# Gathers of the last pass add onto the x rows in place, in a graph network on one core

## The diff under test

Each gather is now an accumulating indirect DMA: its destination is the tile of x rows in `agg_t`, and the gathered row is added there (`compute_op=ALU.add`). VectorE's 79 additions and their semaphore go; the statistics wait for the gather itself. The last pass does not use the buffers `rows[:, 0..7]` any more. The wait for all x rows moves from VectorE to GpSimd, ahead of the first gather. A gather now waits for the landing of the gather eight before it.

```diff
@@ GpSimd
             def gather(t, n):
                 if t >= FS:
-                    pool.wait_ge(f_sum, t - FS + 1)
-                g.indirect_dma_start(out=rows[0:n, t % FS, :], out_offset=None, in_=hbuf[:, :],
-                                     in_offset=bass.IndirectOffsetOnAxis(ap=idx_f[0:n, t:t + 1], axis=0))\
-                 .then_inc(hf_in[t % FS], 16)
+                    pool.wait_ge(hf_in[t % FS], 16 * (t // FS))
+                g.indirect_dma_start(out=final_rows(t, n), out_offset=None, in_=hbuf[:, :],
+                                     in_offset=bass.IndirectOffsetOnAxis(ap=idx_f[0:n, t:t + 1], axis=0),
+                                     compute_op=ALU.add).then_inc(hf_in[t % FS], 16)
+
+            pool.wait_ge(x_in, 16 * (QUADS - 1 + FULL % GX + 1))
@@ VectorE
-            def add(t, n):
+            def spread(t, n):
                 dve.wait_ge(hf_in[t % FS], 16 * (t // FS + 1))
-                own = final_rows(t, n)
-                v.tensor_tensor(own, own, rows[0:n, t % FS, :], ALU.add).then_inc(f_sum, 1)
-
-            def spread(t, n):
-                dve.wait_ge(f_sum, t + 1)
                 v.bn_stats(f_stats[0:n, t % FS, :], final_rows(t, n)).then_inc(f_st, 1)
...
-            dve.wait_ge(x_in, 16 * (QUADS - 1 + FULL % GX + 1))
-            add(*TILES[0])
             for t, n in TILES:
-                if t < FULL:
-                    add(*TILES[t + 1])
                 if t > 0:
                     mean(*TILES[t - 1])
                 spread(t, n)
```

More of the change, by code:

```diff
@@ L302, in build @@
         hf_in = [sem(f"h_tile_in{k}") for k in range(FS)]
-        f_sum = sem("residual_added")
         f_st = sem("final_stats")
```

## What the kernel has to compute

```python
def layer(h, params):
    W, b, g, beta = params
    h = h * norm_out
    agg = segment_sum(h[src], dst, num_segments=n)   # 10000 edges
    agg = agg * norm_in
    out = layer_norm(agg @ W + b, g, beta)
    return gelu(out), None

h, _ = scan(layer, x, (Ws, bs, ln_g, ln_b))          # 8 layers
y = x + h
out = (y - mean(y)) / sqrt(var(y) + 1e-5)            # over the 512 columns
```

## The kernel as it stood

| what | us |
|---|---|
| profiled execution: own time | 1412.95 |
| its span in the profile | 1411.2 |
| first gather of the last pass begins | 1267.97 |
| VectorE busy, whole span | 886.0 |
| GpSimd busy, whole span | 840.8 |
| granted TensorE clock, whole span | 0.878 of full speed |

### One profiled run, no edit

One profiled execution on the slowest core, in us unless ns is written; L12 is line 12 of the kernel. 1 busy time (PEld: TensorE's weight loads), 2 busy tenths in 40 slices (PEclk: granted clock), 3 DMA queues, 4 the chain that ended last, 5 costly groups with the idle time before them and its releaser, 6 DMA issues.

```text
span 1411.2 us, 29463 instructions
## 1 busy us (share of the span) xinstructions
PE 1052.9 (75%) x6307; PEld 861.0 (61%) x6307; DVE 886.0 (63%) x2153; ACT 528.2 (37%) x853; POOL 840.8 (60%) x1023
## 2 busy tenths in 40 slices
PE   7896695886968968958958987899678899960000
PEld 7674244776757757857857866788577778850000
DVE  7766895573654745745744774377543367767786
ACT  5354402433324324333334333433244434432445
POOL 1577104566556555655655656656567656657885
PEclk9776598998989989989989998999899999995555
DMA  9700004426236145263265227612376595557998
GB/s 347 265 4 4 2 0 137 132 97 211 95 121 208 67 159 163 82 199 108 89 194 174 73 97 207 191 71 89 133 204 200 172 359 182 178 190 228 312 321 299
DMA packets 98039, 224.54 MB, mean 159 GB/s; under 512 B 14496, under 2 KB 14496, under 8 KB 97968
## 3 DMA queue, kind: packets, MB, share of 16 engines
q0 software_dynamic: 34432, 104.72, 25.8%
q1 hardware_dynamic: 57104, 107.19, 21.1%
q10 hardware_dynamic: 6432, 11.86, 2.3%
HBM read 137.91 MB, written 85.82 MB: 159 GB/s over the span
## 4 chain that ended last, share of the span: by engine, by line
PE 50%; DMA 15%; POOL 10%; issue 10%; DVE 8%; ACT 3%; DVEq 3%; POOLq 1%; ACTq 0%; SPq 0%
PE ps_y L1264 10%; PE ps_y L1269 10%; PE ps_y L1265 10%; DMA rows<-h_rows,slot 9%; PE ps_a L1235 8%; POOL rows L455 5%; DMA rows<-h_rows,idx_f 3%; POOL rows L506 3%; DMA h_rows<-rows 3%; PE ps_y L1260 2%; PE ps_a L1150 2%; PE ps_y L1169 2%; DVEq L843 2%; PE ps_a L1216 1%; DVE agg_t L606 1%
## 5 line engine op out<-in xcount | busy, mean ns | idle before, releaser
L1235 PE MATMUL ps_a<-sel,rows 128*128 128x128 f32 x2560 | 357.5, 291 | 159.7 <-DMA rows<-h_rows,slot 127.6
L1235 PEld LDWEIGHTS ps_a<-sel,rows 128*128 128x128 f32 x2560 | 321.5, 200 | 197.3 <-issue 195.6
L455 POOL DMA_INDIRECT rows<-h_rows,slot x290 | 276.6, 954 | 142.2 <-issue 119.5
L463 POOL TENSOR_TENSOR s_lo<-agg_t,s_hi 128x512 fp32r<-128x512 f32 x168 | 217.0, 1293 | 196.4 <-ACT s_hi L1034 196.4
L1029 ACT ACTIVATE agg_t<-ps_a 128x508 f32 x320 | 190.8, 596 | 354.0 <-PE ps_a L1235 342.5
L810 DVE TENSOR_SCALAR sel<-iota,by_tile 128x128 f32<-128x128 f32 x344 | 135.3, 397 | 282.8 <-PE ps_a L1235 214.8
L1264 PE MATMUL ps_y<-w_hi,s_hi 128*128 128x512 f32 x672 | 262.5, 391 | 6.5 <-ACT s_hi L1034 6.0
L1265 PE MATMUL ps_y<-w_lo,s_hi 128*128 128x512 f32 x672 | 261.5, 389 | 0.0
L1269 PE MATMUL ps_y<-w_hi,s_lo 128*128 128x512 f32 x672 | 179.6, 389 | 0.0
L889 DVE BATCH_NORM_STATS2 small<-ps_y 128x6 f32<-128x512 f32 x168 | 117.2, 698 | 62.7 <-PE ps_y L1269 58.4
L1264 PEld LDWEIGHTS ps_y<-w_hi,s_hi 128*128 128x128 f32 x672 | 126.1, 188 | 36.9 <-issue 11.1
(11 more groups left out here) (212 smaller groups left out, 1293.1 us busy)
## 6 DMA issues: line engine op xcount, KB each, us to landing
h_rows<-rows SPq DMA_DIRECT2D x124, 256.0 KB, 2.0
h_rows<-agg_t SPq DMA_DIRECT2D x1, 20480.0 KB, 58.7
out<-agg_t SPq DMA_DIRECT2D x78, 256.0 KB, 5.1
agg_t<-in_x SPq DMA_DIRECT2D x19, 1024.0 KB, 6.1
h_rows<-rows ACTq DMA_DIRECT2D x44, 256.0 KB, 2.4
w_raw<-in_Ws SPq DMA_DIRECT2D x32, 256.0 KB, 3.1
rows<-h_rows,slot POOLq DMA_INDIRECT x290, 3.7
rows<-in_ln_g SPq DMA_DIRECT2D x8, 256.0 KB, 3.7
```

Source lines behind the costliest of these rows:

```text
L455: g.indirect_dma_start(out=rows[:, k, :], out_offset=None, in_=table[:, :], in_offset=bass.IndirectOffsetOnAxis(ap=slot[:, k:k + 1], axis=0))\
L463: g.tensor_tensor(s_lo[:, k, :, :], agg_t[:, :, bass.ds(c * P, P)], s_hi[:, k, :, :].bitcast(f32), ALU.subtract).then_inc(lo_ok, 1)
L1235: m = mm(ps_a[k % GS][:, b, :], rows[:, k, b * P:(b + 1) * P], sel[:, k % GS, :], start=True, stop=True)
```

## Measured

New time over old: 1.0247, so slower.

The changed kernel took 1451.1 us (median of ten runs, 1447.64 to 1454.72), the kernel before 1415.07 us beside it: a ratio of 1.0247, with a 95% interval of 1.0227 to 1.0266, or 35 us more by that ratio (the two medians lie 36 us apart). The forecast was 1468 us in 1405 to 1530 us, and slower.

What follows compares the result with a forecast made beforehand. The prediction took the DMA engines to bound the last 143 us, with VectorE and GpSimd near the limit behind. It summed 1413 + 60 (second read) - 5 (additions gone) = 1468 us, range 1405 to 1530 us.

Steps and rivals of the forecast that it cites:

- Slower, by tens of microseconds: Whole kernel, through its last 143 us: predicted 1468 us, with chance 0.68 of being slower by over 0.5%.
- the forecast 55 us: Last pass: likeliest net increase, about 60 us more DMA work less 5 us saved by dropping VectorE's additions.
- There the DMA engines are the limit: Last 143 us: DMA engines were taken as the limit, at shares 0.94, 0.99 and 1.00 once stores join the gathers.
- 83% busy: GpSimd in the last pass: busy 25 of every 30 us, taken as near the limit behind the DMA engines.
- The second read of the destination doubles the gathers' time: Last pass, DMA engines: reading the destination too adds 72.6 us, less 11 us of early slack, about 60 us.
- 72.6 us of queue share: Gathers' part of all 16 DMA engines, 40.5% of 179.2 us, taken as the time a doubling would add.
- gathers would land after 10 us or more: Last pass: landing in 10 us or more instead of 6.1; eight in flight allow one every 1.3 us or more.
- The further risk: GpSimd in the last pass: two descriptors per row, half as much again on 1.06 us per gather, 42 us upwards.
- The time falls by some 5 us: Last pass: without VectorE's additions, if the second read is free, 0.69 us of tail and perhaps 4 us of waits go.
- The buffer waits of 4 us: Last pass: gathers waited 4.3 us for an addition; perhaps 4 us of this would go.
- The moved wait for x costs little: Before the first gather at 1268: x loads, issued by 1262.9, land in about 4 us, so the wait costs little.
- The strongest way to the other side: Last pass: adding fits within the copy's time, giving 1406 us, faster by 0.5%; chance of faster by over 0.5% was 0.20.

## Looking back

### Why the direction was right, and which steps of the prediction missed

**The main cause.** The kernel became slower because an accumulating indirect gather costs GpSimd 1566 ns to issue, where the plain one cost 1059 ns, and GpSimd issues them one after another without ever waiting: 79 times 0.51 us is 40 us. (A plain gather that no addition on VectorE held up took 967 ns, so the accumulation itself adds 0.60 us, and the additions that went gave back 0.09 us of it.) First to last gather grew from 125.7 to 162.3 us, 36.6 us; the tail behind shrank by 2.8 us; the pass is 33.8 us longer, of 35 us in all. With plain gathers in the same structure, which overwrite the x rows in the place of adding to them, the kernel took 1403.8 us, and with such plain gathers and one small GpSimd operation of 0.57 us ahead of each it took 1441.7 us, though the DMA engines were then only about 0.8 busy. With three quarters of the stores left out the accumulating kernel still took 1448.7 us.

**Slower, by tens of microseconds:** right. The argument was that the accumulation costs the DMA engines more than VectorE's additions, which hardly set the end, can give back. This cost is real and would have made the kernel slower by itself: with the power taken off GpSimd, where the DMA engines are the limit, the accumulating kernel took 1440.4 us, ratio 1.0178. So the direction is no luck. But the 35 us that were measured are paid on GpSimd, and that they lie as near to the forecast 55 us as they do is partly luck: a cost on the DMA engines taken too large stood in for one on GpSimd that was left out of the sum.

**"There the DMA engines are the limit":** this step failed. A share of 1.00 showed engines that are full, not engines that set the pace. GpSimd, read as 83% busy and so with slack, had none: ahead of each gather lie 0.30 us (0.18 us behind a power) that count as neither work nor a longer wait for anybody, and 78 times (1.06 + 0.30) plus 17 powers of about 1 us is 123 of the 125.7 us of the stretch. With plain gathers the two limits are almost level. Where GpSimd was then relieved of its power (a multiplication on VectorE in its place), gathers began to wait for landings and the time did not fall (1407.1 us against 1403.8).

**The second read of the destination doubles the gathers' time, 60 us:** the DMA engines do need longer, but the size is too large, and no trace shows the second read apart from the rest. With GpSimd's power taken away both from the accumulating kernel (1440.4 us) and from the one with plain gathers (1407.1 us), accumulation costs the DMA engines 32 to 34 us. The sum took 72.6 us of queue share as if it were capacity. And since GpSimd comes in later by 9 us of the pass, this cost stays hidden in the measured time. That gathers would land after 10 us or more was true only of the kernel without the power (10.0 us); in the changed one it was 6.7 us.

**The further risk, GpSimd writing two descriptors per row, 42 us:** this was named as a risk outside the sum, and its size is what happened: 40 us from the two means. What GpSimd writes is not in a trace. The packets say that 79 plain gathers moved their 10,000 rows in 5,008 packets, two rows in each, and the accumulating ones in 10,000, with 16 small packets per gather in both (6,272 and 11,264 in all). The cost belonged in the sum, as a second engine that the total must be the later of, and not an addition. The Trainium skill, page "DMA: Bandwidth & Descriptors", section "SWDGE vs HWDGE vs iDMA", says that GpSimd computes the descriptor pairs of its own DMAs, and that accumulation can be had only from there. The trace agrees as far as it goes: GpSimd's time rises by 48% and the packets by 80%, while the bytes stay at 20.49 MB.

**"The time falls by some 5 us" from the additions that go:** too small, and put in the wrong place. With plain gathers in the place of the accumulating ones the kernel is 12 us faster than before. The buffer waits of 4 us in the sum were no longer than the gap that every gather has. What went instead is time that additions added to gathers: the gathers' group fell from 83.6 to 76.4 us, because 27 gathers that began while an addition was running had taken 1.24 us on average.

**The moved wait for x costs little:** right; it is also in the kernel with plain gathers, which took 1403.8 us.

The strongest way to the other side, adding within the time of the copy (1406 us), is refuted on both engines: 0.51 us more per gather on GpSimd, 0.4 us (32 us over 79) on the DMA engines.

### What to carry to other kernels

An accumulating indirect DMA is not a free addition: here it cost GpSimd 0.51 us of issuing and the DMA engines 0.4 us per 128 rows of 2 KB, to save 0.69 us on a VectorE that had slack. By these numbers it pays only where neither GpSimd nor the DMA engines are near their limit; no run here has such a case. Before pricing a change by the fullest resource, add up each engine's rhythm, its instruction plus the fixed gap ahead of it, times the count: the one whose sum fills the stretch sets the pace, and when two are level a cost on either is paid.

### What had not been expected of the hardware

The issue time of an accumulating gather was steady: 1.54 us at the start of the pass (1277 to 1283), before any store was under way, and 1.54 us still in the changed kernel with the power taken off GpSimd, at a DMA share of 1.10 and with gathers that took 10.0 us to land (median). It is a fixed price per gather, and not a queue that pushes back.

Plain gathers were slower where one of VectorE's additions was already running when they began. The timeline of the kernel before has two such pairs, with additions that began 0.06 and 0.32 us ahead of the gather, and one pair in which the addition began after the gather:

```profile
1286.95 0.68 DVE L936 TENSOR_TENSOR agg_t<-agg_t,rows 128x512 f32<-128x512 f32 x1
1287.01 1.52 POOL L506 DMA_INDIRECT rows<-h_rows,idx_f  x1 [0.18 <-issue]
...
1315.87 0.69 DVE L936 TENSOR_TENSOR agg_t<-agg_t,rows 128x512 f32<-128x512 f32 x1 [0.51 <-DMA rows<-h_rows,idx_f]
1316.19 1.20 POOL L506 DMA_INDIRECT rows<-h_rows,idx_f  x1 [0.30 <-issue]
...
1342.03 0.95 POOL L506 DMA_INDIRECT rows<-h_rows,idx_f  x1 [0.30 <-issue]
1342.40 0.69 DVE L936 TENSOR_TENSOR agg_t<-agg_t,rows 128x512 f32<-128x512 f32 x1
```

The gather is longer by about what is left of the addition. Of the 79 gathers before, 27 began 0.06 to 0.49 us behind the start of an addition; they took 1.03 to 1.52 us, 1.24 us on average. The other 52 took 0.97 us on average, as all 79 did (0.87 to 1.09 us) once the additions were gone. Additions that began within a gather did not lengthen it (0.95 to 1.02 us where they lay wholly inside), and neither did the statistics, which read one tile in the place of two (22 gathers began while they ran, 0.96 us on average). The 27 gathers lost 7.3 us together, which is the whole fall of the group from 83.6 to 76.4 us. So part of the 12 us is a cost that the additions put on GpSimd and not on VectorE's own chain. The Trainium skill, page "SBUF — State Buffer", says in its list of practical consequences that a VectorE instruction with two SBUF inputs contends with a GpSimd instruction that reads SBUF; the 27 gathers, 1.24 us in the place of 0.97 us, agree with that. The same list infers that descriptor generation is not held by such an addition; the gathers of 0.95 us with an addition inside them are in line with it, so that what is held seems to be something that a gather does at its start, which no run here shows by itself.

GpSimd's power also looks slower behind an accumulating gather: its record took 1.04 us behind plain gathers (19 in the kernel with plain gathers took 19.8 us) and 1.6 us behind accumulating ones. But it overlaps the end of the gather ahead of it, and adds about 1 us to the distance from gather to gather in the changed kernel. Records on GpSimd can't simply be added; that distance is the safer reading.
